# Causal-attention weights and the first batch's queries and keys made inside the feed-forward stage ahead

### Which function is being tuned?

```python
def _L0_ffn_ref(x, ...):          # W1, W2 composed from 32 chosen low-rank pairs each
    h = gelu(x @ W1)              # 256 -> 1024
    return h @ W2                 # 1024 -> 256

def _L1_attn_ref(x, Wq, Wk, Wv, Wo):
    H, HD = 16, 16
    q, k, v = (x @ W.T for W in (Wq, Wk, Wv))      # split into 16 heads of 16
    scores = q @ k.T / sqrt(HD) - slope[h] * (j - i)
    scores = where(j <= i, scores, -inf)
    return (softmax(scores) @ v) @ Wo.T
x = x + _layernorm(_L0_ffn_ref(_layernorm(x), ...))
x = x + _layernorm(_L1_attn_ref(_layernorm(x), ...))
```

### What was edited?

Weights: Wq, Wk, Wv, Wo are loaded at the start of `ffn_gelu`'s block, turned by PE at the end of its step 0, and split into high and low parts by ACT and DVE there. Tokens: two more token groups, numbers 8 and 9, which are groups 0 and 1 of `x` (batch 0) after their update, go through the network's own norm and turning in steps 7 and 8. Queries and keys of batch 0: eight projections (48 matmuls of 512 columns), two at the start of step 8, two at its end, four in step 9, each split and stored to `d_scratch` there. The causal block for batch 0 starts with the constants' loads, quad 0's loads (slot 0 on the SP queue, slot 1 on the ACT queue) and the value projection. On the SP queue the loads of quads 1 to 3 now wait until the constants' rows have landed in `keys` and `queries`. Buffers that the network gives up for this (`act_ring`, `yn`) move into the shared buffer. The clean-up of semaphores between the two stages is gone.

```diff
+def turned_weights(banks, m, kt):
+    return banks[:, 4 + m, kt * E:(kt + 1) * E].rearrange("x (q p n) -> x q p n", q=QUADS, p=QPAIRS)
+
+
+def split_weights_view(t, m, kt):
+
+    if m < 2:
+        return t[:, m, kt, :].rearrange("x (q n p) -> x q p n", q=QUADS, p=QPAIRS)
+    return t[:, m, kt, :].rearrange("x (q p n) -> x q p n", q=QUADS, p=QPAIRS)
+def causal_weights(c, k):
+
+    c.w_hi = c.sb("e_w_hi", [P, 4, KT, E], F32R, "right")
+    c.w_lo = c.sb("e_w_lo", [P, 4, KT, E], F32R, "right")
+    c.part_hi = c.sb("e_part_hi", [P, 4, G], F32, "right")
+    c.raw = c.part_hi[:].rearrange("p m (a e) -> p m a e", a=KT)
+    c.part_lo = k.shared[:, 8 * G:12 * G].rearrange("p (r n) -> p r n", r=4)
...
+        n = ffn_buffers(sb, sem, "b_", c, k.shared[:, 4 * G:8 * G].rearrange("p (g t e) -> p g t e", g=2, t=GT))
         compose_weights(nc, sem, k, ins, n, w1_hi[:], w1_lo[:], w2_hi[:], w2_lo[:])
+        causal_weights(c, k)
-        act_ring = sb("b_act_ring", [P, RING, G])
+        act_ring = k.shared[:, 0:RING * G].rearrange("p (r n) -> p r n", r=RING)
...
+        EARLY = [(g, m, half) for g in range(2) for m in range(2) for half in range(KT)]
+        EARLY_BANKS = (2, 3, 2, 3, 2, 3, 4, 5)
+        SCALES = (float(D) ** -0.5, 1.0)
+
         with nc.Block() as block:
+
+            @block.sync
+            def _(sp):
+                for m, name in enumerate(("Wq", "Wk", "Wv", "Wo")):
+                    sp.dma_start(c.raw[:, m], ins["L1_attn_" + name].rearrange("(a p) i -> p a i", p=P))\
+                      .then_inc(c.w_in, 16)
+                for i, (g, m, half) in enumerate(EARLY):
+                    for part, tile in enumerate((c.part_hi, c.part_lo)):
+                        sp.wait_ge((c.qk_hi, c.qk_lo)[part], i + 1)
+                        sp.dma_start(c.scratch[0, m, part, half * P:(half + 1) * P, g * G:(g + 1) * G],
+                                     tile[:, i % 4, :]).then_inc(c.stored[i % 4], 16)
...
+                def turn_weights():
+                    pe.wait_ge(c.w_in, 64)
+                    for m in range(4):
+                        for kt in range(KT):
+                            for a in range(KT):
+                                last = pe.transpose(banks[:, 4 + m, kt * E + a * P:kt * E + (a + 1) * P],
+                                                    c.raw[:, m, a, kt * P:(kt + 1) * P], ident[:])
+                        last.then_inc(c.w_turned, 1)
+
+                def project_early(numbers):
+                    for i in numbers:
+                        g, m, half = EARLY[i]
+                        pe.wait_ge(n.xt_lo_done, KT * (U + g + 1))
+                        if i < 2:
+                            pe.wait_ge(s_gelu, FT * U)
+                        elif i < 6:
+                            pe.wait_ge(c.qk_lo, i - 1)
+                        else:
+                            pe.wait_ge(n.normed, GT * (U - 1))
+                        products(pe, banks[:, EARLY_BANKS[i], :], [pr for kt in range(KT) for pr in split3(
+                            (c.w_hi[:, m, kt, half * P:(half + 1) * P], c.w_lo[:, m, kt, half * P:(half + 1) * P]),
+                            (n.xt_hi[:, g, kt, :], n.xt_lo[:, g, kt, :]))]).then_inc(c.qk, 1)
...
+                    if is_step(u, U):
+                        project_early(range(0, 2))
+                    if is_step(u, 1):
+                        pe.wait_ge(c.w_lo_done, 4 * KT)
                     if is_unit(u - 1):
                         down(u - 1, 1 - par, (0, 1))
-                    if is_unit(u + 1):
+                    if takes_tokens(n, u + 1):
                         turn_tokens(pe, n, k, u + 1, 1 - par)
                     if is_unit(u - 1):
                         down(u - 1, 1 - par, (2, 3))
+                    if is_step(u, 0):
+                        turn_weights()
+                    if is_step(u, U):
+                        project_early(range(2, 4))
+                    if is_step(u, U + 1):
+                        project_early(range(4, 8))
...
+                def early_high(numbers):
+                    for i in numbers:
+                        act.wait_ge(c.qk, i + 1)
+                        if i >= 4:
+                            act.wait_ge(c.stored[i % 4], 32)
+                        act.activation(c.part_hi[:, i % 4, :].bitcast(F32R), banks[:, EARLY_BANKS[i], :], ACT.Copy,
+                                       scale=SCALES[EARLY[i][1]]).then_inc(c.qk_hi, 1)
...
+                    if is_step(u, U):
+                        early_high(range(0, 2))
+                    if takes_tokens(n, u + 1):
...
+                    if is_step(u, 0):
+                        for m in range(4):
+                            act.wait_ge(c.w_turned, m + 1)
+                            for kt in range(KT):
+                                act.activation(split_weights_view(c.w_hi, m, kt), turned_weights(banks, m, kt),
+                                               ACT.Copy).then_inc(c.w_hi_done, 1)
+                    if is_step(u, U):
+                        early_high(range(2, 4))
+                    if is_step(u, U + 1):
+                        early_high(range(4, 8))
...
+                def early_low(numbers):
+                    for i in numbers:
+                        dve.wait_ge(c.qk_hi, i + 1)
+                        dve.scalar_tensor_tensor(c.part_lo[:, i % 4, :].bitcast(F32R), banks[:, EARLY_BANKS[i], :],
+                                                 SCALES[EARLY[i][1]], c.part_hi[:, i % 4, :], ALU.mult, ALU.subtract)\
+                           .then_inc(c.qk_lo, 1)
...
+                    if is_step(u, U):
+                        early_low(range(0, 2))
                     norms_after(dve, n, k, u, par, ys)
-                    if is_unit(u + 1):
+                    if takes_tokens(n, u + 1):
                         low_tokens(dve, n, k, u + 1, 1 - par)
+                    if is_step(u, 0):
+                        for m in range(4):
+                            for kt in range(KT):
+                                dve.wait_ge(c.w_hi_done, KT * (m + 1))
+                                dve.tensor_tensor(split_weights_view(c.w_lo, m, kt), turned_weights(banks, m, kt),
+                                                  split_weights_view(c.w_hi, m, kt).bitcast(F32), ALU.subtract)\
+                                   .then_inc(c.w_lo_done, 1)
+                    if is_step(u, U):
+                        early_low(range(2, 4))
+                    if is_step(u, U + 1):
+                        early_low(range(4, 8))
...
+    n.extra = (GROUPS, GROUPS + 1) if c is not None else ()
+    n.xt_hi, n.xt_lo = (c.xt_hi, c.xt_lo) if c is not None else (
...
+def takes_tokens(n, u):
+    return is_unit(u) or isinstance(u, int) and u in n.extra
...
 def tile(k, u, t):
+    if isinstance(u, int):
+        return k.x[:, GT * (u % GROUPS) + t, :]
     return k.x[:, bass.ds(GT * u + t, 1), :].rearrange("p a n -> p (a n)")
...
-        raw = prob[:, 1].rearrange("p h n -> p (h n)").rearrange("p (m a e) -> p m a e", m=4, a=KT)
...
+        s_qk, s_qk_hi, s_qk_lo, s_stored = c.qk, c.qk_hi, c.qk_lo, c.stored
...
-                        for m in range(4):
-                            sp.dma_start(raw[:, m], weights[m].rearrange("(a p) i -> p a i", p=P)).then_inc(s_w, 16)
                         sp.dma_start(rows_raw, consts["alibi"].rearrange("a s r q p n -> (a s r q p) n"))\
                           .then_inc(s_rows_raw, 16)
                         for to, name in ((late_raw, "late_key"), (ident_raw, "ident")):
                             for slot in range(SLOTS):
                                 sp.dma_start(to[ROWS * slot:ROWS * (slot + 1)],
                                              consts[name].rearrange("(c p) n -> p c n", c=SLOTS)).then_inc(s_late, 16)
-                    for n in range(8):
+                    for n in range(0 if is_first(b) else 8):
...
                     for s in s_stored:
                         wait_before(sp, s, 64 * b + 64)
                     load(sp, b, 0, range(1) if is_first(b) else range(SLOTS))
+                    if is_first(b):
+                        sp.wait_ge(s_rows, 16 * SLOTS * (2 + S // (QUADS * P)))
                     for quad in range(1, QUADS if is_first(b) else 1):
                         load(sp, b, quad)
...
-                def turn_weights():
-                    pe.wait_ge(s_w, 64)
-                    for m in range(4):
-                        for kt in range(KT):
-                            for a in range(KT):
-                                last = pe.transpose(banks[:, C_BANKS[m], kt * E + a * P:kt * E + (a + 1) * P],
-                                                    raw[:, m, a, kt * P:(kt + 1) * P], ident[:])
-                        last.then_inc(s_w_turned, 1)
-
                 def project_qk(b):
                     if is_first(b):
-                        turn_weights()
```

(137 more changed lines are left out.)

### What did one profiled run look like?

How to read it: one execution, slowest core, us unless ns; L and a number is a source line. 1 busy time by engine, 2 the same in 40 slices (tenths; PEclk the granted TensorE clock), 3 DMA queues, 4 the chain that set the end, 5 groups by cost and what they waited for, 6 DMA issues and landing times. The chain is left out here.

```text
span 1700.6 us, 25283 instructions
## 1 busy us (share of the span) xinstructions
PE 1367.4 (80%) x8729; PEld 945.9 (56%) x8729; DVE 1111.8 (65%) x2389; ACT 800.3 (47%) x1380; POOL 513.4 (30%) x571
## 2 busy tenths in 40 slices
PE   2887889649897999955788888888888887549997
PEld 1465555338785888944454455445545442337776
DVE  3679879743355576445878866886687760366786
ACT  3355553324453333220256655665566666355552
POOL 1331706315113455410112112121112221125664
PEclk7888968759997999965689999998999997678999
DMA  4000000209640000069234324432534100100001
GB/s 148 0 1 0 1 1 1 62 1 202 124 109 0 1 0 1 1 158 124 27 115 61 39 39 125 52 45 33 136 40 64 14 3 1 39 13 1 25 25 50
DMA packets 80659, 80.07 MB, mean 47 GB/s; under 512 B 51377, under 2 KB 66529, under 8 KB 77473
## 3 DMA queue, kind: packets, MB, share of 16 engines
q1 hardware_dynamic: 62560, 70.25, 20.4%
q10 hardware_dynamic: 16800, 7.67, 2.3%
q0 software_dynamic: 1184, 0.70, 0.7%
HBM read 56.43 MB, written 20.97 MB: 46 GB/s over the span
## 5 line engine op out<-in xcount | busy, mean ns | idle before, releaser
L1992 ACT ACTIVATE shared<-banks 128x512 f32<-128x512 f32 x576 | 313.2, 597 | 244.5 <-PE banks L1806 237.8
L2112 DVE TENSOR_REDUCE d_top<-banks 128x1 f32<-128x512 f32 (+3 forms) x512 | 275.3, 583 | 95.9 <-PE banks L1839 79.9
L2207 POOL TENSOR_SCALAR_AFFINE_SELECT shared<-shared 128x256 f32<-128x256 f32 (+1 forms) x320 | 115.4, 361 | 561.1 <-ACT shared L1992 553.6
L1806 PE MATMUL banks<-d_queries,d_keys 54*128 54x512 f32 (+3 forms) x768 | 153.5, 438 | 51.7 <-ACT shared L1992 44.8
L1825 PE MATMUL banks<-d_keys,d_queries 52*128 52x512 f32 (+3 forms) x768 | 153.6, 439 | 44.9 <-DMA d_queries<-d_scratch 13.6
L1855 PE MATMUL banks<-shared,d_value 128*17 128x512 f32 (+3 forms) x1536 | 170.7, 537 | 15.7 <-POOL shared L2207 13.3
L1806 PEld LDWEIGHTS banks<-d_queries,d_keys 54*128 54x128 f32 x768 | 69.2, 197 | 198.5 <-ACT shared L1992 155.1
L1825 PEld LDWEIGHTS banks<-d_keys,d_queries 52*128 52x128 f32 x768 | 74.0, 211 | 87.8 <-DVE d_top L2112 31.4
L2112 DVE TENSOR_REDUCE d_top_late<-banks 128x1 f32<-128x256 f32 (+3 forms) x256 | 112.1, 481 | 16.0 <-PE banks L1839 16.0
L1380 POOL TENSOR_TENSOR b_h_lo<-b_act_ring,b_h_hi 128x512 fp32r<-128x512 f32 x64 | 84.5, 1329 | 87.0 <-DVE b_h_hi L1363 87.0
L2540 POOL TENSOR_TENSOR shared<-shared 128x512 f32<-128x512 f32 x64 | 85.3, 1357 | 77.9 <-ACT shared L2419 77.7
(11 more groups left out here) (360 smaller groups left out, 3428.0 us busy)
## 6 DMA issues: line engine op xcount, KB each, us to landing
d_keys<-d_scratch SPq DMA_DIRECT2D x93, 128.0 KB, 6.7
d_queries<-d_scratch SPq DMA_DIRECT2D x93, 128.0 KB, 8.7
d_scratch<-d_part_hi SPq DMA_DIRECT2D x32, 256.0 KB, 2.1
d_scratch<-d_part_lo SPq DMA_DIRECT2D x32, 256.0 KB, 2.1
shared<-in_L_ffn_fc_B_dram SPq DMA_DIRECT2D x23, 256.0 KB, 3.7
c_raw_a<-in_L_ffn_fc_A_dram SPq DMA_DIRECT2D x20, 256.0 KB, 3.6
x<-in_L_attn_x_dram SPq DMA_DIRECT2D x4, 1024.0 KB, 8.4
out_dram<-x SPq DMA_DIRECT2D x8, 512.0 KB, 2.9
```

The costliest lines, as they stand in the source:

```text
L1806: last = pe.matmul(banks[:, S_BANK + (first + slot) % BANKS, off:off + G - at], keys[rows, quad, p, kt * P:(kt + 1) * P], queries[rows, qu ...
L1992: act.activation(prob[:, n % PROBS, h, :], banks[:, S_BANK + i % BANKS, :], ACT.Exp)\
L2112: dve.tensor_reduce(out, banks[:, MAX_BANK + (HEADS * n + h) % max_ring(unit), off * P:(off + width) * P], AX_X, ALU.max, negate=True)\
L2207: pool.affine_select(out=tri, in_=tri, pattern=pattern, compare_op=ALU.is_ge, fill=0.0, base=0, channel_multiplier=-1).then_inc(s_causal, 1)
```

### How fast was the old version?

| what | before |
|---|---|
| median of 3 runs | 1709.1 us (1700.24 to 1710.6) |
| profiled execution, its own time | 1702.31 us |
| its span | 1700.6 us |
| PE busy | 1367.4 us, 80% |
| DVE / ACT / POOL busy | 1111.8 / 800.3 / 513.4 us |
| PE busy from 500 to 660 us, in `ffn_gelu` | 144.87 of 160 us |
| PE busy from 660 to 680 and from 680 to 700 us | 20.00 of 20 us each |
| granted TensorE clock, mean of the span | 0.876 |

### What was predicted before the run?

The prediction took the bare prologue between network and causal maxima, 61.5 us, as the boundary acted on; maxima starting near 763 us instead of 782 gain 19 us, so 1709.1 - 19 = 1690 us, range 1679 to 1702.

### Did it help?

New time over old: 0.9887, so faster.

The median fell from 1707.28 to 1688.08 us: ratio 0.9887, 95% interval 0.9853 to 0.9922. Run again beside the experiments, on another set of runs of the kernel before (median 1708.54 us), the changed kernel took 1691.81 us, ratio 0.9929 (0.9904 to 0.9953). A gain of 13.3 to 16.4 us lies in both intervals. The profiled execution has a span of 1687.0 us, against 1700.6, 13.6 us less.

The account below looks back on a forecast made before the run.

Parts of the forecast that it names:

- Which work stands where: Boundary from network's last matmul to first maxima, 61.5 us: prologue overlaps none of the network; afterwards PE pays inside the network.
- The price inside the network: In the network: 2 us weights, 2 us tokens, 11 us for 48 products, 2 us disturbed steps; causal block some 13 us later.
- disturbed first steps: At the network's start: 2 us added for its changed first steps; 10 us in the forecast's slow case.
- The part behind the last down-projection: In the network's drain: the remaining work hides there; output norm, splits and stores end near 740, causal block starts near 742.
- the weights, put at 2 us: In the network: PE's added work for the moved weights, estimated at 2 us from the turning and projection rows.
- The landing of the constants' rows: At the causal block's start: GpSimd issues row copies from 749 to 754 us, last landing near 763; before, copies took 10.3 us.
- The sum: At the boundary: maxima start near 763 us against 782, 19 us gained; 1709.1 - 19 = 1690 us.
- Nothing given back by the held loads: In causal attention: quads 1 to 3, 4.7 MB, take 37 us, each ahead of the maxima that want it.

### Why was the prediction right, with two steps that missed?

The time was predicted at 1690 us, range 1679 to 1702, and 1688.08 us was measured.

**The main cause.** The gain comes from the boundary between the GELU network and causal attention: from the network's first turning of tokens to the first maxima it is 265.9 us before the change and 253.1 after, 252.4 in a second trace of it. The network pays 8.3 us for the weights, tokens, projections and splits (212.6 to 220.9 us), and the causal block reaches its maxima in 32.2 us instead of 53.3. With the weights alone moved, and no load held, 7.1 us of the 12.8 is there, and the kernel takes 0.9949 of the time before (0.9918 to 0.9981). The tokens and projections bring the other 5.7, and only with the hold: with the loads of quads 1 to 3 not held back the maxima start 274.0 us after the first turning, and the kernel takes 1716.19 us, 1.0078 of the time before.

**Which work stands where: right.** The forecast had nothing of the prologue overlap the network before, the network grow by the work moved into it, and the constants' rows instead of quad 0's load set the start of the maxima. PE's wait after the change, 24.84 us, ends with `d_keys<-d_top_rows`, where before 13.59 us ended with `d_queries<-d_scratch`.

**The price inside the network: too high.** It was put at 15 us of PE's work and 2 us of disturbed first steps, and the causal block was to start 13 us later. About 7 us of the work and the 2 us, 9 together, were to stand ahead of the network's last down-projection. It started 8.3 us later (220.9 against 212.6 us after the first turning). The part behind the last down-projection was sized right: the forecast's times leave 12.5 us from there to the block's first DMA, and it took 13.0, against 8.1 before. The part ahead of it was not: the last down-projection came 3.5 us later (207.9 against 204.4 us after the first turning) instead of 9. The terms that missed are the weights, put at 2 us, and the disturbed first steps, put at another 2. With the weights alone moved, the last down-projection came 0.5 us sooner than before (203.9 us).

Rows of PE show why, of the kernel before and then of the changed one:

```profile
536.82 1.97 PE L1481 MATMUL banks<-ident,b_xn 128*128 128x128 f32 x8 [4.78 <-DVE b_xn L1431]
540.20 0.79 PE L116 MATMUL banks<-b_xt_hi,b_w_hi 128*128 128x512 f32 x1 [1.41 <-DVE b_xt_lo L1497]
...
545.48 0.63 PE L116 MATMUL banks<-b_xt_hi,b_w_hi 128*128 128x512 f32 x1
```

```profile
530.23 1.97 PE L1617 MATMUL banks<-ident,b_xn 128*128 128x128 f32 x8 [4.82 <-DVE b_xn L1567]
531.99 3.62 PE L1354 MATMUL banks<-ident,e_part_hi 128*128 128x128 f32 x16
...
536.26 0.39 PE L116 MATMUL banks<-e_xt_hi,b_w_lo 128*128 128x512 f32 x1
```

The weights' turning (3.62 us, L1354) fills the 1.41 us for which PE waited, and it takes the slow clock on itself. Before, PE had stood idle for 4.78 us, and 14 matmuls of 512 columns behind the second turning then ran about 0.43 us apart, at the 1.2 GHz level, until 546.31. After the change only two did, and from 536.26 on they are 0.23 us apart. The granted clock over the 20 us that start 20 us after the first turning is 0.74 before, 0.83 and 0.91 in the two traces of the change, and 0.83 with the weights alone. The Trainium skill, TensorE: Matmul & The Clock Gate, Part 1, has an idle PE clocked at half rate and released by activity; these rows agree. So the third turning comes 0.9 us sooner than before (42.9 against 43.8 us after the first), 3.6 us of extra work included. About 1 us more comes back between the stages: from the network's last add to the block's first DMA it is 1.3 us before and 0.3 with the weights alone, where the clean-up between them is gone. In the changed kernel it is 2.2 us (728.32 to 730.47), for SP issues the last stores until 730.06.

**The landing of the constants' rows: too short.** GpSimd was expected to issue the eight copies from 749 to 754 us and the last of them to land 9 us later. It began 228.0 us after the first turning, 5 us sooner than forecast, and the last copy landed 20.7 us after its issue. Against the forecast the last issue was 6 us sooner and the landing 12 us longer, so the maxima came 253.1 us after the first turning instead of 247. The step that failed is that the copies' landing was read from the kernel before, and from the wrong row of it. The 10.3 us it went by are the median of two other copies; the last copy took 13.5 us there, so 4.5 of the 12 us were to be seen before the change. The other 7.2 are the loads of quad 0, which the forecast set beside the copies and charged nothing for. What shares the engines with the copies sets their landing:

| beside the row copies | last copy lands after |
|---|---|
| nothing (quad 0's loads held too) | 13.5 us |
| quad 0's loads, 1.57 MB (the change) | 20.7 us |
| all four quads' loads, 6.3 MB (no hold) | 41.4 us |

That the engines take turns between the queues fits the Trainium skill, DMA: Bandwidth & Descriptors, Queues, rings and completion order: each DMA engine goes round the queues that have work, a packet at a time. By that rule a copy in GpSimd's queue isn't ahead of the loads on the SP and ACT queues, whichever was issued first, and the three landings agree. Why the copies are slow even alone isn't shown by a run. They write 4 or 2 partitions each, and their tail moves 17 to 23 GB/s. The Trainium skill, SBUF — State Buffer, The DMA port swizzle, gives 27.6 GB/s for partitions 0 to 3, which are on one port; the tail's rate is below it, so that one port could be the limit is a guess.

**The sum: 19 us forecast at the boundary, 13 measured there.** The two misses pulled against each other, 5 us too dear in the network and 12 us too cheap in the landing. Maxima at 763 us were forecast and they began at 762.66, but the network itself had begun at 509.58 instead of 516.05, 6.5 us that belong to unchanged stages in that one execution. So the forecast fell on the measured median partly by luck, by the spread of the runs. The first comparison gives a gain of 19.2 us (13 to 25); the second gives 12.1 us by its ratio (8 to 16), with medians 16.7 us apart. The 12.8 and 13.5 us of the two traces lie inside the second and at the lower edge of the first.

**Nothing given back by the held loads: right.** Held from 736 to 762.43 us, the loads of quads 1 to 3 were in before they were wanted: in the 240 us behind the first maxima no wait of an engine ends with one of them. From the first maxima to the first normalised context of batch 0 it is 75.8 us in both kernels.

**What stays open.** In both traces of the changed kernel the last quads of causal attention ran at the half clock, and from first maxima to the ternary stage it took 706.0 and 710.4 us, against 699.8 before, 701.5 with no load held, 703.4 with quad 0 held too and 703.2 with the weights alone. The 60 us that start 626 us after the first maxima, before and with the change:

```profile
1408.00:1468.00 60.00, 47.32 (x279) 19.52 (x276) 6.25 (x14) 34.37 (x64) 10.01 (x28) 0.70 0.00 1
```

```profile
1388.70:1448.70 60.00, 49.71 (x230) 15.98 (x223) 2.73 (x8) 29.36 (x55) 9.96 (x28) 0.50 0.00 1
```

The columns are PE, PEld, DVE, ACT, POOL, granted clock, DMA share and GB/s: 0.70 against 0.50. The second trace of the change has 0.50 there too, and the three variants 0.69. The program of these quads is the same in all. In these two traces the stretch is 6.2 and 10.6 us longer than before, against 12.8 and 13.5 gained at the boundary. Two traces can't tell whether the change brings this on, and it was not tried.

### What carries over to other kernels?

Work that stands bare between two stages can be moved into the drain of the first, and fill-in work placed where an engine waits anyway can cost nothing there, the more so where it also brings TensorE's clock back; but read what the new chain waits for before counting the whole gap. When a prologue shrinks, small transfers that used to land unseen become its end: let bulk loads that are wanted later wait until they have landed (24.4 us here). Loads that are wanted at the same moment go beside them: holding quad 0's as well cost 5.9 us at the boundary. Take a transfer's landing time from a run in which the same traffic stands beside it, and compare two traces from a mark ahead of the change, not from the start of the span.

### What did the runs show of the hardware that was not expected?

A copy of 32 KB into two partitions, the last of eight (0.66 MB in all), took 13.5 us to land with no load beside them, 20.7 us beside 1.57 MB of loads and 41.4 us beside 6.3 MB. The DMA engines counted as full in three very different stretches: at 389 GB/s while batch 0's queries and keys were stored, at 126 while they were loaded back, and at 47 with the constants alone. The rows, of the kernel before and then of the one with quad 0 held:

```profile
756.40:765.00 8.60, 7.18 (x42) 6.01 (x41) 3.24 (x5) 2.39 (x4) 0.00 (x0) 1.00 1.02 389
```

```profile
743.00:749.00 6.00, 0.00 (x0) 0.00 (x0) 0.00 (x0) 0.00 (x0) 0.02 (x1) 0.57 0.97 47
```

A busy share of the DMA engines says that they are occupied, not what they move.
